# Four PSUM banks for the first max pass, the second batch's norm inside it, and seven more warm-up products

### What does this kernel compute?

```python
q = layernorm(x); k = v = ctx                        # 16 heads of 16 features
scores = einsum('bhqd,bhkd->bhqk', q, k) / 4         # |query - key| <= 64, else -inf
attn = softmax(scores)
x = x + tanh(g_xattn) * (attn @ v @ W_proj.T + b_proj)
h = layernorm(x)
top = top_k(h @ Wg.T, 2)                             # 2 of 8 experts
x = x + tanh(g_ffn) * sum_e gate_e * (silu(h @ W1_e.T) * (h @ W2_e.T)) @ W3_e.T
```

### What was edited?

The max units of batch 0 use the four banks PS0, PS1, PT0 and PT1 in turn, each waiting for the unit four before it. The scaling of batch 1 (`xn`) moves from behind `mturn` into the pass, behind its sixteenth unit. The turning of batch 1's queries, which writes PT0 and PT1, waits until all 24 maxima are taken, and four unread products follow it. Ahead of the pass 17 unread products stand behind the wait for the query parts, where there were 10.

```diff
--- before.py
+++ after.py
@@ -173,8 +173,8 @@
     steps = [("ln1", 0), ("xn", 0), ("qturn", 0), ("part1", 0, 0), ("split", 0, 0), ("part1", 0, 1), ("split", 0, 1),
              ("stack", 0, 0), ("part1", 1, 0), ("split", 1, 0), ("vcopy", 0)]
     smax = [("smax", 0, u) for u in range(NS * TPB)]
-    steps += smax[0:10] + [("ln1", 1)] + smax[10:]
-    steps += [("mrow", 0), ("mturn", 0), ("xn", 1), ("qturn", 1), ("part1", 1, 1), ("split", 1, 1), ("stack", 1, 0),
+    steps += smax[0:10] + [("ln1", 1)] + smax[10:16] + [("xn", 1)] + smax[16:]
+    steps += [("mrow", 0), ("mturn", 0), ("qturn", 1), ("part1", 1, 1), ("split", 1, 1), ("stack", 1, 0),
               ("stack", 1, 1), ("bias",)]
 
     second = {4: [("vcopy", 1), ("xbias", 0)], 6: [("xbias", 1)]}
@@ -461,6 +461,9 @@
 
         def max_bank(i):
 
+            if i < NS * TPB:
+
+                return (PS + PT)[i % 4], i - 3
             return PS[i % 2], i - 1
 
         def queries_of(kt):
@@ -1171,6 +1174,8 @@
                     b = step[1]
                     if b:
                         pe.wait_ge(parts_ready[1], 2 * b - 1)
+                    if b == 1:
+                        pe.wait_ge(max_taken, NS * TPB)
                     if b >= 3:
 
                         pe.wait_ge(ts_ready, freed["gturn", b - 3, 1])
@@ -1181,13 +1186,16 @@
                             last = nc.tensor.transpose(PT[blk][:, t * P:(t + 1) * P],
                                                        XN[:, t, blk, :, :].rearrange("p c h -> p (c h)"), ident)
                         last.then_inc(q_turned, 1)
+                    if b == 1:
+
+                        keep_warm(4)
                 elif kind == "smax":
                     b, (t, heads) = step[1], max_unit(step[2])
                     if step == ("smax", 0, 0):
                         pe.wait_ge(cb_in, 16)
                         keep_warm(6)
                         pe.wait_ge(parts_ready[1], 2)
-                        keep_warm(10)
+                        keep_warm(17)
                     if step[2] % (NS * TPB // 2) == 0:
                         for side in range(2):
                             stacks_landed(pe, b, side, step[2] // (NS * TPB // 2))
```

### What did one profiled run look like?

The page is one execution under the profiler, slowest core; times in us unless marked ns, Lnnn a source line. Parts: engine busy times, 40 slices in busy tenths (PEclk is TensorE's granted clock), DMA queues, the critical chain, the costliest instruction groups (busy, mean ns, idle before and its releaser), DMA issues.

```text
span 452.0 us, 9847 instructions
## 1 busy us (share of the span) xinstructions
PE 368.5 (82%) x3273; PEld 200.4 (44%) x3277; DVE 296.5 (66%) x694; ACT 189.4 (42%) x322; POOL 134.9 (30%) x106
## 2 busy tenths in 40 slices
PE   2488697899866899789688850899999999999980
PEld 1133354457533475446353440345555554455540
DVE  5377789966889669965887899354445554555540
ACT  2000353454542545356777543144444444444430
POOL 1061043000308202240204526014443433434443
PEclk9855599999998999989889955799999999999997
DMA  5994289939516947220126935268988878778664
GB/s 164 243 274 128 63 276 419 240 111 353 196 36 195 282 101 224 83 75 1 48 69 195 393 135 189 49 118 149 157 116 153 138 129 143 130 135 139 118 105 46
DMA packets 103258, 71.41 MB, mean 158 GB/s; under 512 B 72159, under 2 KB 94495, under 8 KB 103199
## 3 DMA queue, kind: packets, MB, share of 16 engines
q1 hardware_dynamic: 88230, 57.90, 47.8%
q0 software_dynamic: 7728, 11.44, 13.5%
q10 hardware_dynamic: 7260, 1.55, 2.1%
HBM read 30.26 MB, written 13.42 MB: 97 GB/s over the span
## 4 chain that ended last, share of the span: by engine, by line
PE 52%; DVE 29%; DMA 8%; issue 4%; POOL 3%; SPq 2%; ACT 1%; POOLq 0%; ACTq 0%; DVEq 0%
PE PT L1332 12%; PE PS L1332 11%; DVE MX L929 6%; PE PY L1343 4%; PE PS L1211 4%; PE PM L1343 3%; DVE MXW L993 3%; PE PK L1246 2%; PE PY L1267 2%; PE PK L1251 2%; PE PS L1204 2%; PE PY L1345 2%; SPq L477 2%; PE PM L1345 2%; DVE PART L923 2%
## 5 line engine op out<-in xcount | busy, mean ns | idle before, releaser
L758 ACT ACTIVATE PR<-PK 128x384 f32<-128x384 f32 (+1 forms) x128 | 66.2, 544 | 74.5 <-PE PK L1251 74.0
L707 POOL DMA_INDIRECT out<-PR,XG x39 | 61.0, 1564 | 104.7 <-DMA out<-PR,XG 64.4
L929 DVE TENSOR_REDUCE MX<-PS 128x3 f32<-128x480 f32 (+1 forms) x96 | 55.6, 598 | 21.5 <-PE PS L1211 20.4
L1246 PE MATMUL PK<-CB 128*128 128x384 bf16 (+1 forms) x128 | 49.0, 383 | 4.8 <-DMA QS<-MT 2.8
L693 POOL DMA_INDIRECT xs<-XR,POS x32 | 35.4, 1105 | 46.6 <-DVE XR L1093 34.3
L1251 PE MATMUL PK<-QS,KS 99*128 99x192 bf16 (+1 forms) x256 | 48.9, 274 | 0.0
L811 ACT ACTIVATE VA<-VA 128x512 f16<-128x512 f32 x39 | 24.6, 630 | 56.8 <-DVE VA L1118 56.8
L1121 DVE TENSOR_TENSOR VA<-VA 128x512 f16<-128x512 f32 x39 | 27.0, 692 | 27.2 <-ACT VA L811 27.2
L1204 PE MATMUL PS<-CB 128*128 128x96 bf16 (+3 forms) x192 | 27.6, 230 | 16.1 <-DVE MX L929 12.5
L1267 PE MATMUL PY<-PR,VA 128*32 128x192 f32 (+1 forms) x512 | 39.8, 378 | 0.7 <-ACT PR L758 0.7
L1211 PE MATMUL PS<-KS,QS 96*32 96x160 bf16 (+2 forms) x1024 | 40.1, 257 | 0.0
(11 more groups left out here) (203 smaller groups left out, 635.5 us busy)
## 6 DMA issues: line engine op xcount, KB each, us to landing
W1S<-w SPq DMA_DIRECT2D x27, 512.0 KB, 6.1
QS<-PART SPq DMA_DIRECT2D x42, 128.0 KB, 3.2
KS<-PART SPq DMA_DIRECT2D x36, 128.0 KB, 3.4
C<-w SPq DMA_DIRECT2D x8, 512.0 KB, 5.3
VA<-w SPq DMA_DIRECT2D x5, 512.0 KB, 9.5
X<-x SPq DMA_DIRECT2D x4, 512.0 KB, 8.0
W1S<-ctx_t SPq DMA_DIRECT2D x4, 512.0 KB, 6.1
C<-ctx_in SPq DMA_DIRECT2D x4, 512.0 KB, 7.6
```

The lines of the kernel that those rows point to most:

```text
L707: pool.indirect_dma_start(out[:, :], bass.IndirectOffsetOnAxis(XG[:, j, 0:1].bitcast(U32), 0), YO[:, j % 4, :], None, compute_op=ALU.add). ...
L758: nc.scalar.activation(PR[:, n % P_BUFS, 2 * pair:2 * pair + 2, 0:w], PK[pair][:, 0:2 * w].rearrange("p (h q) -> p h q", h=2), ACT.Exp).th ...
L929: nc.vector.tensor_reduce(MX[:, b % 2, t, heads.start:heads.stop:DB], max_bank(i)[0][:, 0:nh * BAND].rearrange("p (h c) -> p h c", h=nh), ...
L1246: nc.tensor.matmul(bank_, ident_b, CB[:, C_MT + c0:C_MT + c0 + w].unsqueeze(1).to_broadcast([P, 2, w]), start=True, stop=False, skip_group ...
```

### What were the times without the change?

| What | Value |
|---|---|
| Median of 3 runs | 455.22 us (455.22 to 457.69) |
| The profiled execution's own time | 454.33 us |
| Its span, first to last instruction | 452.0 us |
| Mean granted TensorE clock (1.0 is 2.4 GHz) | 0.902 |
| TensorE matmuls busy | 368.5 us, 82% |
| VectorE busy | 296.5 us, 66% |
| ScalarE busy | 189.4 us, 42% |
| Share of the chain that ended last: PE, DVE, DMA | 52%, 29%, 8% |

### Faster or slower?

Change in run time: -0.83%.

| Kernel | Median | Range | Runs |
|---|---|---|---|
| before | 455.95 us | 453.58 to 460.25 | 20 |
| changed | 452.64 us | 449.78 to 454.99 | 20 |

The ratio of changed to before is 0.9917, 95% interval 0.9897 to 0.9937: faster by 0.83%, or 3.8 us of 455.95 us. That is under 1% and clear of noise. The profiled execution of the changed kernel took 452.34 us, its span 450.2 us at a mean clock of 0.914; before it took 454.33 us, 452.0 us and 0.902. Of the executions of the experiments one is in the slow state and in no ratio: 459.60 us, of six of the changed kernel with 10 unread products.

The account below looks back on a forecast made before the run. It took TensorE at half clock and its mutual stops with VectorE to bound the first max pass; 2.7 + 1.2 = 3.9 us at half clock, 5.1 at full, mean 4.5: 455.2 - 4.5 = 450.7 us, range 447.5 to 454.5.

Parts of the forecast that it names:

- The end of the pass, 2.7 us earlier: First max pass: four banks remove most of TensorE's 2.67 us stall, balancing both engines at half clock; ends about 2.7 us earlier.
- The queries turned 1.2 us sooner behind the pass: Behind the first max pass: ready queries follow the turned max rows at once, worth about 1.2 us.
- The clock, at even odds 1.2 us more: Seven more products may keep full clock into the pass; transposes and turned max rows about halve, 1.2 us more, even odds.
- I take it whole: From the first pass to the kernel's end: chained work and transfers move earlier too, so the whole 4.5 us counts.
- the full-clock case: Full clock lasts into the first max pass, then bound by VectorE: total gain 5.1 us, against 3.9 us at half clock.
- The rival, a half clock behind 57 us that gives the gain back: Behind 57 us: ten more half-clock microseconds could give back 5 us, about 459 us; slower by over 1% given 0.06.

### Why was the prediction right, and where its sum was off?

It forecast 450.7 us (447.5 to 454.5) from 455.2 us, a gain of 4.5 us. Measured: 452.64 us, and a gain of 3.8 us by the ratio 0.9917 (0.9897 to 0.9937). The direction and the main mechanism were right, and the time lies in the range.

**The main cause** is the four banks. TensorE and VectorE stop one another less in the first max pass, which took 19.3 us in the changed kernel against 23.0 us before. With the four banks put in alone the kernel took 453.14 us against 456.62 us, ratio 0.9930 (0.9906 to 0.9954): about 3.2 of the 3.8 us.

**The end of the pass, 2.7 us earlier,** was too small: it came 3.94 us earlier (41.61 for 45.55 us), 0.27 us of it from an earlier start. The step read the gain as TensorE's one wait of 2.67 us behind the norm statistics. But on two banks TensorE stood idle for 3.96 of the pass's 23.00 us, 1.29 us of it in short stretches beside that one. With four banks and the clock at half level throughout, the pass took 19.8 us, 3.2 us less than before, with the norm's scaling inside it; with the full clock in its first part it took 19.3 us, another 0.5 us less.

**The queries turned 1.2 us sooner behind the pass** was right. From the max rows (the split and turned maxima, the first work behind the pass) to the scaling of batch 2 it took 12.80 us before and 11.55 us after, 1.25 us less; with the four banks alone it stayed at 12.81 us. Moved alone, with two banks, the norm's scaling showed no difference at the end (ratio 1.0005, 0.9966 to 1.0044), an interval that doesn't exclude the 1.2 us.

**The clock, at even odds 1.2 us more,** is a term of the sum that failed: it brought next to nothing. In the changed kernel's profile the full level did last into the pass, but TensorE then filled its four banks sooner and waited 3.81 us behind VectorE's norm step, and in that wait the clock went back to half level; the transposes took 1.97 us, as they did before (1.94 us). With 10 products instead of 17 the changed kernel had half clock throughout the pass, began the max rows 0.12 us later and had nearly the same ratio to before, 0.9910 (0.9880 to 0.9939). The part of the reasoning that holds is that VectorE bounds the pass at full clock. What it missed is that VectorE's last statistics step was held there by GpSimd: it took 3.21 us, to within 0.02 us of the end of GpSimd's setting of VA, the tile of the values, and 1.49 us when GpSimd's work was reordered so that it paused earlier. The Trainium skill, page SBUF - State Buffer, section Who interferes with whom, says that a VectorE instruction in a two-port mode and a GpSimd instruction exclude one another on a shared pair of ports, the second to issue waiting for the whole of the first. The step of 1.49 us agrees, as it ended 0.02 us behind the GpSimd instruction that was running when it began; the one of 3.21 us waited beyond that, for a GpSimd instruction that began 1.39 us after it. No run shows in which mode the step ran.

**"I take it whole"**, the gain at the pass carried to the kernel's end without loss, is the step that failed for the profiled execution. The lead of 5.19 us at 53 us, near the 5.1 us of the full-clock case, was 2.73 us at 85 us and 1.8 us at the end. At 67.1 us TensorE waited 2.27 us for VectorE, which was splitting the next queries; the clock fell to half until about 75 us, and the work behind ran slower. The kernel before had the same wait in its profiled execution and kept its full clock. With nine unread products in that wait the changed kernel kept 4.88 us at the same place. But the same products made the kernel before faster too, 0.9936 (0.9895 to 0.9976), and the two filled kernels lie 3.5 us apart, 451.97 and 455.45 us, about as far as the two unfilled ones. So this fall explains most of the loss of this pair of profiles, and not the size of the measured gain. It came on two banks too, in the profile with the norm moved alone, and the times suggest that it comes and goes in executions of the kernel before as well, though no profile of that kernel shows it. What made 3.8 us at the end of some 5 us at 53 us isn't settled. Between the filled kernels the lead was 6.0 us when the last max rows began (186.98 and 193.01 us) and 4.1 us in span. The clock from 200 to 240 us was 0.83 in the changed kernel with its wait filled and 0.92 in the other, and 0.83 and 0.91 in the pair without the products. But it was 0.91 with four banks too, when GpSimd's copy of the values came later. No run put that fall to the test.

**Luck.** That the sum came within 0.7 us of the measured gain is in part two errors that cancel. The end of the pass and the turned queries together gave 5.19 us in the profile where 3.9 us stood in the sum, the clock gave nothing of its 0.6 us of weighted gain, and at the end the measured gain was some 1.4 us smaller than that lead.

**The rival, a half clock behind 57 us that gives the gain back,** named the right place and a real mechanism with too high a price: 1.2 to 2.6 us in the four profiles that show the fall, where it had 5 us. The idle stretch ahead of that fall was not made by the change: it is 2.27 us in the kernel before too.

### What carries over to other kernels?

When two engines alternate over two buffers, don't take the longest wait for the whole gain of more buffers. Here that wait was 2.67 us, the stretch was 3.96 us longer than the busier engine's work in it, and at the same half clock four banks gave 3.2 us. The larger difference is the better first estimate, as an upper one. Warm-up products pay only if the engine stays fed behind them. Seven of them raised the clock in the pass here and moved its end by 0.12 us, so ask what bounds the stretch at full clock before adding them. When two profiles differ by the clock behind an identical wait, fill the wait in both kernels before putting the difference down to the change. Here the kernel before gained 0.64% by it.

### What did the runs show of the hardware?

- An identical wait of TensorE may or may not cost the clock. Six executions had 2.27 or 2.28 us of idle at the same point of the program; four were granted 0.50 for some 3 to 7 us, from 0.7 us before its end to 1.9 us behind it, and two kept 1.00. In the changed kernel this made 2.75 us of work take 4.74 us. The Trainium skill, page TensorE: Matmul & The Clock Gate, section What's actually happening, calls the gate's watch free-running, so that the point of change depends on where in it the first product lands. These executions fit that in one thing, that the outcome differs behind the same wait; none shows the watch itself.
- More speed can end in a longer wait. With the full level at the start of the pass TensorE reached VectorE's norm step with all four banks full, waited 3.81 us and fell from full to half clock in that wait; with ten unread products ahead of the pass, at half level, it waited 0.56 us. The clock was back in full at 48.2 us in the first case and already at 46 us in the second.
- A VectorE step of four numbers for each partition took 0.17 us with GpSimd idle, and 1.01 us (before), 1.49 us (GpSimd's values later) and 3.21 us (changed) beside GpSimd's work. Behind the last of these, three maxima are recorded with starts from 31.33 us on and ends of 33.16 to 33.17 us, the first of them 1.83 us long where it takes 0.66 us elsewhere: the held step held their ends too.
